# Fetching a layer's regrouped values, and reloading a table, behind the eviction of k's transposes

### What is the reference?

```python
def attn_layer(x, Wqkv, qs, ksc, Wo):
    q, k, v = split(x @ Wqkv, 3)                 # 16 heads of 64 each
    q, k = rotary(l2norm(q) * qs), rotary(l2norm(k) * ksc)
    # a window of 32 queries looks at its own 32 keys and the 32 before them
    out = softmax(mask(q @ k.T * 8)) @ v
    return out @ Wo

def ffn_layer(x, g, bln, W1, b1, W2, b2):
    hg = layernorm(x) @ W1 + b1
    a, gate = split(hg, 2)
    return a * gelu(gate) @ W2 + b2

for i in range(6):
    x = attn_layer(shift_tokens(x), ...) + x
    x = ffn_layer(shift_tokens(x), ...) + x
```

### What was edited?

SyncE's queue waits for the third count of `te` of tile s - 1, the eviction of k's transposes in slot s, between the store of the values of tile s - 1 and the fetch of those of tile s - 2. The load of the table of exponentials moves in ScalarE's program from behind the last gate to behind the eviction of k's transposes in the same slot (d = 2), with one square, the halo, and the evictions of q, E and k in between.

```diff
             if is_tile(s - 1):
                 values_out(s - 1)
+                sp.wait_ge(te.sem, te.at(s - 1, 3))
             if is_tile(s - 2):
                 values_in(s - 2)
...
             act.activation(G[0:c, i, :], PC[0:c, i % 2, :], ACT.Gelu, bias=b1[0:c, 1, i:i + 1]).then_inc(gd.sem, 1)
-            if i == NCH - 1:
-                act.preload_act_table_set(LOG_EXP)
...
             if is_tile(s - 1):
                 transpose_k(s - 1)
+            if d == 2 and is_step(u - 2):
+                act.preload_act_table_set(LOG_EXP)
             if is_tile(s + 1):
                 input_T(s + 1)
```

### Where does the old version spend its time?

The page is one execution under the profiler, slowest core; times in us unless marked ns, Lnnn a source line. Parts: engine busy times, 40 slices in busy tenths (PEclk is TensorE's granted clock), DMA queues, the critical chain, the costliest instruction groups (busy, mean ns, idle before and its releaser), DMA issues.

```text
span 3708.9 us, 160860 instructions
## 1 busy us (share of the span) xinstructions
PE 3570.2 (96%) x70252; PEld 2617.1 (71%) x70252; DVE 3156.6 (85%) x4422; ACT 2840.5 (77%) x5234; POOL 2507.6 (68%) x2051
## 2 busy tenths in 40 slices
PE   7999999869999999999999999999999999999997
PEld 3222222357888888888888888888888888888885
DVE  7999999568888888888888888888888888888884
ACT  3999999757777777777777777777777777777773
POOL 3222111278878787777888787877788887778883
PEclk7999999989999999999999999999999999999998
DMA  4110000034444444444444444444444444444442
GB/s 121 39 42 23 23 20 18 15 90 112 123 112 113 120 117 118 117 113 109 125 112 122 114 112 125 111 118 118 113 116 118 115 123 111 129 114 112 115 118 67
DMA packets 210249, 366.46 MB, mean 99 GB/s; under 512 B 37107, under 2 KB 81735, under 8 KB 209223
## 3 DMA queue, kind: packets, MB, share of 16 engines
q1 hardware_dynamic: 209482, 355.05, 35.6%
HBM read 236.73 MB, written 111.67 MB: 94 GB/s over the span
## 4 chain that ended last, share of the span: by engine, by line
PE 72%; POOL 3%; issue 1%; ACT 1%; DVE 1%; DMA 0%; POOLq 0%; ACTq 0%; SPq 0%; DVEq 0%
PE PA L1343 14%; PE PB L1419 10%; PE PD L1371 9%; PE PD L1432 9%; PE PB L1343 7%; PE PC L1393 6%; PE PA L1402 4%; PE PC L1457 3%; PE PC L1466 3%; PE PC L1450 3%; PE PC L1387 2%; POOL T L1271 1%; PE PD L1335 1%; POOL Ew L1247 1%; PE PC L1441 0%
## 5 line engine op out<-in xcount | busy, mean ns | idle before, releaser
L1253 POOL TENSOR_TENSOR T<-T 128x1024 f32<-128x1024 f32 x384 | 908.3, 2378 | 27.5 <-DVE T L1712 27.3
L1271 POOL TENSOR_TENSOR T<-T,rn 128x1024 f32<-128x1024 f32 x384 | 731.1, 1904 | 27.7 <-POOL rn L1264 1.3
L1343 PE MATMUL PA<-Wqkv,XS 128*128 128x512 f32 x2304 | 632.5, 410 | 18.7 <-DVE XS L1666 7.9
L759 DVE TENSOR_REDUCE negmax<-p_max 128x1 f32<-128x1024 f32 x512 | 589.1, 1215 | 16.4 <-PE p_max L659 14.2
L821 ACT ACTIVATE E<-p_low 128x512 f32<-128x512 f32 x1024 | 554.0, 596 | 28.9 <-PE p_low L683 18.2
L1343 PEld LDWEIGHTS PA<-Wqkv,XS 128*128 128x128 f32 x2304 | 417.1, 194 | 99.5 <-issue 18.5
L1718 DVE TENSOR_REDUCE ss<-SQ 128x32 f32<-128x2048 f32 x192 | 436.8, 2275 | 0.0
L1540 ACT ACTIVATE SQ<-PA 128x512 f32<-128x512 f32 x384 | 208.6, 597 | 291.7 <-PE PA L1343 291.6
L1684 DVE TENSOR_REDUCE sm<-Ew 128x16 f32<-128x1024 f32 x192 | 233.5, 1216 | 219.0 <-ACT Ew L1556 219.0
L1432 PEld LDWEIGHTS PD<-Wo,OT 128*128 128x128 f32 x3072 | 367.8, 192 | 72.0 <-issue 71.8
L1371 PE MATMUL PD<-ident,T 128*128 128x128 f32 x3072 | 409.6, 276 | 7.7 <-POOL T L1271 6.4
(11 more groups left out here) (161 smaller groups left out, 6836.7 us busy)
## 6 DMA issues: line engine op xcount, KB each, us to landing
VW<-v_rows SPq DMA_DIRECT2D x768, 256.0 KB, 5.1
v_rows<-Vs SPq DMA_DIRECT2D x192, 512.0 KB, 3.4
Wraw<-in_Wqkv SPq DMA_DIRECT2D x40, 192.0 KB, 4.4
QA<-parts_q SPq DMA_DIRECT2D x384, 16.0 KB
KA<-parts_k SPq DMA_DIRECT2D x192, 32.0 KB
fs<-XC SPq DMA_DIRECT2D x48, 127.0 KB
parts_q<-AO SPq DMA_DIRECT2D x8, 384.0 KB, 2.6
parts_k<-AO SPq DMA_DIRECT2D x8, 384.0 KB, 3.3
```

The costliest lines, as they stand in the source:

```text
L759: dve.tensor_reduce(negmax[:, qh, c, qt:qt + 1], p_max[:, k % 2, :], axis=AX.X, op=ALU.max, negate=True).then_inc(s_mr.sem, 1)
L1253: pool.tensor_tensor(out=t_, in0=t_, in1=T2[:, i * HALF:(i + 1) * HALF], op=ALU.add).then_inc(ad.sem, 1)
L1271: pool.tensor_tensor(out=t_, in0=t_, in1=rn[:, p, i * LH:(i + 1) * LH].unsqueeze(2).broadcast_to([P, LH, LD]), op=ALU.mult).then_inc(no.se ...
L1343: mm = pe.matmul(pair[:, half, :], XS[:, b, i, 1:P + 1], Wqkv[:, l % 2, j, lo:lo + 512], start=(k == 0), stop=(k == 2))
```

### How fast was the old version?

| | |
|---|---|
| Time, median of 3 runs | 3718.47 us (3708.7 to 3722.63) |
| Profiled execution, its time | 3710.72 us |
| Profiled execution, span | 3708.9 us |
| PE (TensorE matmul) busy | 3570.2 us, 96% |
| DVE (VectorE) busy | 3156.6 us, 85% |
| ACT (ScalarE) busy | 2840.5 us, 77% |
| POOL (GpSimd) busy | 2507.6 us, 68% |
| VW<-v_rows | 768 DMAs of 256.0 KB, 5.1 us from issue to landing |
| v_rows<-Vs | 192 DMAs of 512.0 KB, 3.4 us from issue to landing |

### What was predicted before the run?

The prediction took TensorE to set the time in the layers. It summed 3718.5 - 5 (instruction supply) + 1 (moved table load) = about 3714 us, 8 times in 10 between 3692 and 3730.

### What happened to the run time?

Run time stayed within half a per cent, down by 0.43%.

The changed kernel takes 3697.93 us (median of 8 runs, 3695.48 to 3700.69) against 3712.1 us for the kernel before (median of 8 runs, 3707.17 to 3722.63): the medians differ by 14.2 us. The ratio of the means is 0.9957, 95% interval 0.9943 to 0.9971, or 16 us. The profiled execution spans 3697.8 us, against 3708.9 before.

A forecast was written before the change was run, and what follows sets the result against it.

The forecast's parts named there:

- the wait for the regrouped values: TensorE's wait for VW: issued at 2024.3, in by about 2033, wanted near 2037, so it should stay hidden.
- instructions are held up behind the values: Sixteen output matmuls: 2.28 us against 1.78 a slot later; up to 24 us to save, 5 us counted.
- The discount: Only about a fifth of the possible 24 us, 5 us, was counted for TensorE's instruction supply.
- the collision: Instruction fetches queueing behind the values on full DMA engines; the change might equally shift it into the output matmuls.
- The 0.50 us: Possible saving per step in the sixteen output matmuls, 48 x 0.50 = 24 us.
- the moved table load: ScalarE's 1.28 us load: OT ends at 2057.65, before output matmuls at 2057.90; slipped exponentials cost 1 us in all.
- the square that starts 0.7 us sooner: On ScalarE, moving the table load lets the square, now starting at 2048.95, start about 0.7 us earlier.

### Why was the prediction right in its direction and far too small?

The main cause of the measured outcome is the new wait of SyncE's queue: it lets TensorE's 16 KB instruction fetch go ahead of the values' megabyte. (A slot is one stage of the software pipeline, d = 0 to 3 its place in a step of four; its length is taken from its scores to the next ones.) With the wait alone the kernel took 3690.64 us beside 3705.63 before, and the slot d = 0 fell from a mean of 13.90 us to 13.33. With the wait in the slots d = 0 alone it took 3694.66.

- *Forecast: 3714 us, in a range of 3692 to 3730, faster by 4.5 us.* Measured: 3697.93 us, 14.2 us less than the 3712.1 of the kernel before in the same comparison. The time lies in the range; the gain is three times the forecast. The forecast started from 3718.5 us, the median of three runs of the kernel before, which lies 6 us above the median of eight.
- *Forecast: the wait for the regrouped values stays hidden, with the fetch issued 3.4 us later.* It did: the values are issued at 5.54 us into the slot instead of 2.15 and are used in the next slot, and no wait for them shows.
- *Forecast: instructions are held up behind the values, which costs the output matmuls of one slot in four about 0.50 us; a fifth of it, 5 us, was counted.* The mechanism was right and this term was mis-sized. From the first of the sixteen matmuls to the next projection it took a median of 2.41 us and takes 1.78. All of it went, not a fifth: 0.54 us a step in the mean, 48 x 0.54 = 26 us. The discount had stood for the fear that the collision only moves. The collision didn't come back: the packet of instructions starts at 5.47 us into the slot when nothing is in front, so values issued at 5.54 us stand behind it and not before it. The 0.50 us itself was read from a single pair of groups, 2.28 us at 2027.33 and 1.78 at 2057.90; these stand two slots apart, not one, but the size came out near the measured one. Issued from 3.42 us on, behind q's eviction, they held it up in some slots: in 8 of 46 two neighbours of the sixteen stood over 0.3 us apart, against 23 before and none with the later wait, and that kernel took 3695.35 us.
- *Not forecast: part comes back a slot later.* With slot d = 0 shorter by 0.54 us, TensorE reaches k's transposes of d = 1 before GpSimd has normalised k, and that slot grew by 0.28 us (mean), 48 x 0.28 = 13 us. The chain of waits goes through GpSimd's three passes there, and with the wait alone the transposes' weight loads start 0.11 to 0.12 us behind GpSimd's pass, while the evictions of q, the other thing they wait for, end no later in the slot than before. The kernel before shows it too: after its short slots d = 0 the next one takes 15.65 us, after its long ones 15.29. With the Newton step on the norms left out, so that they were delivered 0.9 us sooner, this slot fell by 0.08 us only, as GpSimd then waited 0.79 us for VectorE's sums; no run gave the 13 us back.
- *Forecast: the moved table load costs 1 us in all, because OT, the evicted attention output, would still be there 0.25 us before the output matmuls.* OT came 0.6 us later, as forecast, yet the slack was read from the row of the matmuls, at 2057.90 in the chain of waits. OT is the weight operand, and its first weight load stood at 2057.31 in the old trace, 0.6 us earlier. So there was no such slack, and the move costs 0.14 us a step by the slots' medians with and without it (15.335 and 15.222 us in d = 2, 15.435 and 15.409 in d = 3), 7 us. The totals don't fix this price: with the wait, 3697.93 us with the move and 3690.64 without come from different comparisons, whose kernels before differ by 6.5 us. With the move alone the kernel was slower than before, 3716.95 us against 3705.63, ratio 1.0031 (1.0017 to 1.0046). So the square that starts 0.7 us sooner bought nothing that outweighs it.

The terms by the means of the intervals are -0.54 + 0.28 + 0.04 + 0.03 = -0.19 us a step, 9 of the 11.1 us by which the layers shrank in the trace; the rest stands in the first and last tiles, which the means leave out. The move of the table load was a loss inside a gain.

On the table load, the Trainium skill, "ScalarE: Activation LUTs", section on what ACT_TABLE_LOAD costs, states about 1283 ns and a drain of about 1380 ns besides. The trace agrees on the first (1.28 us); behind the load of the changed kernel the next activation starts within 0.02 us (2045.34 + 1.28, then 2046.64), and the eviction ahead ends 0.01 us before it (2044.95 + 0.38), so no drain shows on either side of this load, and the measurement decides here.

### What carries over to other kernels?

Where a long unrolled program keeps TensorE at its limit, look for gaps that nothing released, always at the same instruction, and set the instruction queue's packets beside the data DMAs. A transfer that isn't urgent can be issued behind the instruction fetch; here a wait on a semaphore that falls at the right time did it, for 0.4% of the time. Read the slack of an eviction from the weight load when the evicted tile is the weight operand, not from the matmul. Before a stage is shortened, look at how much slack the next one has: here 0.65 us saved in one slot met 0.3 us of slack in the next. Measure the parts of a change apart, beside the same kernel before: here the wait alone was 12 to 15 us faster than it and the table move alone 11 us slower.

### What did the runs show that I had not expected?

- A packet of 16 KB of instructions started 2.3 us late behind four DMAs of 256 KB issued 3.4 to 0.9 us before it was wanted, and only 1.3 us late behind the same four issued 2.1 to 0.8 us before. What sets the delay stays open.
- The sixteenth output matmul resumed 1.46 to 1.51 us after the packet's end in three kernels (before, the table load alone, the wait for q).
- The scatter became smaller with the wait: 25 runs of the kernel before on one chip spread over 17.3 us (3698.27 to 3715.61), 5 of the kernel with the wait for k over 3.1 us (3689.99 to 3693.1). The fetches may be the reason, but this isn't shown: with the wait in d = 0 alone no output matmul of d = 0 stalls in the trace, and its 10 runs still spread over 9.3 us.
